# Normed attention: order of a slot's copies, reciprocals and weighted sums

## The edit

The order of four things in a slot is altered, and three entries of the tables. VectorE and ScalarE copy the transposes of pair s - 1 earlier in their slot (VectorE right behind the maxima, ScalarE first of all), ScalarE's projection copies move behind the exponentials, and VectorE's denominators and reciprocals are those of pair s + 1 at the end of slot s instead of those of pair s in its middle. TensorE does the weighted sums in odd slots, one slot later, and with them the copies of the widened reciprocals and the normalisation; it transposes ScalarE's head first. Of the items, V0 moves from slot -5 to slot -1, and the last batch's two output tiles from slots 13 and 14 to 11 and 12.

```diff
-                -6: ("q0a", "q1a"), -5: ("k1ha", "k1la", "V0"), -4: ("k0ha", "k0la", "V1"), -2: ("q0b", "q1b"),
-                -1: ("k1hb", "k1lb"), 0: ("k0hb", "k0lb"), 13: ("O0",), 14: ("O1",)}
-    FIRST, LAST = -20, END + 15
+                -6: ("q0a", "q1a"), -5: ("k1ha", "k1la"), -4: ("k0ha", "k0la", "V1"), -2: ("q0b", "q1b"),
+                -1: ("k1hb", "k1lb", "V0"), 0: ("k0hb", "k0lb"), 13: ("O0",), 14: ("O1",)}
+    LAST_AT = {11: ("O0",), 12: ("O1",)}
+    FIRST, LAST = -20, END + 5
...
-        found = [(b, n) for b in range(B) for n in ITEMS_AT.get(s - PAIRS * b, ())]
+        found = []
+        for b in range(B):
+            at = s - PAIRS * b
+            named = ITEMS_AT.get(at, ()) if b < B - 1 or at < PAIRS else LAST_AT.get(at, ())
+            found += [(b, n) for n in named]
...
                 if 0 <= s + 1 < END:
                     top(s + 1, 0)
                     top(s + 1, 1)
+                if 0 <= s - 1 < END:
+                    turned_back(s - 1)
                 for b, n in items(s):
                     if n[0] in "qk" and not by_scalar(n):
                         unit(b, n)
-                if 0 <= s < END:
-                    denominators(s)
-                if 0 <= s - 1 < END:
-                    turned_back(s - 1)
-                if s % 2 == 1 and 3 <= s <= END + 1:
-                    normalise((s - 3) // 2)
+                if s % 2 == 0 and 4 <= s <= END + 2:
+                    normalise((s - 4) // 2)
...
                     if n[0] == "O":
                         add_out(b, int(n[1]))
+                if 0 <= s + 1 < END:
+                    denominators(s + 1)
...
             for s in range(FIRST, LAST):
+                if 0 <= s - 1 < END:
+                    turned_back(s - 1)
+                if 0 <= s + 1 < END:
+                    exponentials(s + 1, 0)
+                    exponentials(s + 1, 1)
+                if s % 2 == 0 and 4 <= s <= END + 2:
+                    turned_denominators((s - 4) // 2)
                 for b, n in items(s):
                     if n[0] in "qk" and by_scalar(n):
                         unit(b, n)
-                if 0 <= s + 1 < END:
-                    exponentials(s + 1, 0)
-                    exponentials(s + 1, 1)
-                if 0 <= s - 1 < END:
-                    turned_back(s - 1)
-                if s % 2 == 1 and 3 <= s <= END + 1:
-                    turned_denominators((s - 3) // 2)
-                for b, n in due(s, HIGH_AT):
-                    high_part(b, n)
-                for b, n in items(s):
                     if n == "C":
                         turned_context(b)
...
                         values(b, n)
+                for b, n in due(s, HIGH_AT):
+                    high_part(b, n)
...
-                for j in range(2):
+                for j in (1, 0):
                     ge(eng, pt_done[j], g)
...
-                if s % 2 == 0 and 2 <= s <= END:
-                    weighted((s - 2) // 2)
+                if s % 2 == 1 and 3 <= s <= END + 1:
+                    weighted((s - 3) // 2)
```

## The program it belongs to

```python
q = _ln((x @ Wq + bq).reshape(b, s1, H, HD), qn_w, qn_b)      # H = 16 heads of HD = 32
k = _ln(kv[..., :HD], kn_w, kn_b)                             # 240 tokens
k_dca, v_dca = _ln(kv_dca[:, :, 0], kn_dca_w, kn_dca_b), kv_dca[:, :, 1]   # 16 tokens
ctx = _attn(qT, k, v) + DCA_WEIGHT * _attn(qT, k_dca, v_dca)  # softmax(q k / sqrt(HD)) v
return ctx @ Wo + bo
x = x + tanh(g_xattn[1]) * (that, of _layernorm(x))
```

## The kernel as it stood

| | before |
|---|---|
| median of 3 runs | 2596.84 us (2594.59 to 2598.42) |
| the profiled execution | 2597.22 us, span 2595.2 us |
| TensorE busy over the span | 2297.4 us (89%) |
| VectorE, ScalarE, GpSimd busy | 1498.2, 1153.1, 704.5 us (58%, 44%, 27%) |
| mean granted clock | 0.943 |
| first and last score matmul of the stage | 1675.62 and 2149.62 us |

### Profiler output for the unedited kernel

The page is one execution under the profiler, slowest core; times in us unless marked ns, Lnnn a source line. Parts: engine busy times, 40 slices in busy tenths (PEclk is TensorE's granted clock), DMA queues, the critical chain, the costliest instruction groups (busy, mean ns, idle before and its releaser), DMA issues. The chain is left out here.

```text
span 2595.2 us, 39893 instructions
## 1 busy us (share of the span) xinstructions
PE 2297.4 (89%) x13511; PEld 1746.6 (67%) x13511; DVE 1498.2 (58%) x2745; ACT 1153.1 (44%) x2840; POOL 704.5 (27%) x709
## 2 busy tenths in 40 slices
PE   3789999998599899999999994789999766699999
PEld 1456556665399899999999993355555444588887
DVE  5566666665567456666666664456666546435352
ACT  1477666666233145555555551355555442101010
POOL 2122222221206324444444441544443300000000
PEclk9799999998799999999999997889999878899999
DMA  8000000000314558888888875000000003000001
GB/s 300 9 6 6 2 6 5 6 1 1 105 38 48 131 167 235 237 245 244 233 239 235 246 205 160 8 5 5 5 5 1 1 1 146 1 1 0 0 0 65
DMA packets 138650, 217.43 MB, mean 84 GB/s; under 512 B 31000, under 2 KB 85400, under 8 KB 137238
## 3 DMA queue, kind: packets, MB, share of 16 engines
q1 hardware_dynamic: 110752, 165.56, 20.2%
q0 software_dynamic: 27712, 49.50, 9.7%
HBM read 167.74 MB, written 47.25 MB: 83 GB/s over the span
## 5 line engine op out<-in xcount | busy, mean ns | idle before, releaser
L600 ACT ACTIVATE a_P<-a_SC,a_nm 128x256 f32<-128x256 f32 x512 | 236.2, 475 | 124.2 <-DVE a_nm L515 124.2
L1186 POOL DMA_INDIRECT b_y_rows<-b_ysb,b_entry x94 | 175.9, 1871 | 349.1 <-ACT b_ysb L1329 334.4
L515 DVE TENSOR_REDUCE a_nm<-a_SC 128x2 f32<-128x512 f32 x256 | 164.8, 685 | 179.7 <-PE a_SC L745 179.7
L2541 PE MATMUL d_Y<-d_mh,d_xT 128*128 128x512 f32 x1024 | 254.6, 391 | 13.0 <-DVE d_ml L2493 13.0
L1398 DVE TENSOR_TENSOR b_wl<-b_raw,b_wh 128x1472 fp32r<-128x1472 f32 x147 | 243.2, 1681 | 2.7 <-ACT b_wh L1321 2.7
L2541 PEld LDWEIGHTS d_Y<-d_mh,d_xT 128*128 128x128 f32 x1024 | 193.2, 189 | 53.5 <-issue 13.3
L1321 ACT ACTIVATE b_wh<-b_raw 128x1472 fp32r<-128x1472 f32 x147 | 205.2, 1435 | 1.5 <-DMA b_raw<-in_L_ffn_sd 1.4
L2497 DVE SCALAR_TENSOR_TENSOR X<-d_Y,d_gb,X 128x512 f32<-128x512 f32 x128 | 92.9, 751 | 172.0 <-PE d_Y L2541 171.9
L756 PEld LDWEIGHTS a_T<-ident,a_P 128*128 128x128 f32 x1024 | 123.5, 148 | 68.1 <-issue 40.5
L1880 DVE TENSOR_REDUCE c_nm<-c_SC 128x2 f32<-128x480 f32 x128 | 83.4, 652 | 139.0 <-PE c_SC L2141 138.5
L756 PE MATMUL a_T<-ident,a_P 128*128 128x128 f32 x1024 | 148.5, 287 | 13.6 <-DVE a_PT L527 11.9
(11 more groups left out here) (402 smaller groups left out, 5425.5 us busy)
## 6 DMA issues: line engine op xcount, KB each, us to landing
b_raw<-in_L_ffn_wg SPq DMA_DIRECT2D x47, 704.0 KB
b_raw<-in_L_ffn_wu SPq DMA_DIRECT2D x47, 704.0 KB
b_raw<-in_L_ffn_wd SPq DMA_DIRECT2D x47, 512.0 KB
b_raw<-in_L_ffn_wd SPq DMA_DIRECT2D x47, 192.0 KB
table<-st_zeros SPq DMA_DIRECT2D x4, 2048.0 KB
d_M<-table SPq DMA_DIRECT2D x4, 2048.0 KB, 20.6
X<-in_x SPq DMA_DIRECT2D x4, 1024.0 KB, 18.3
b_xn_rows<-b_xg SPq DMA_DIRECT2D x16, 256.0 KB, 2.0
```

The costliest lines, as they stand in the source:

```text
L515: eng.tensor_reduce(nm[:, g % 4, j, :], SC[j][:, :].rearrange("p (t k) -> p t k", t=BT), AX.X, ALU.max, negate=True).then_inc(topped, 1)
L600: e = eng.activation(Pr[:, i, t, :], SC[j][:, t * S:(t + 1) * S], ACT.Exp, bias=nm[:, g % 4, j, t:t + 1], accum_out=den[:, h, t:t + 1])
L1186: eng.indirect_dma_start(out=y_rows, out_offset=bass.IndirectOffsetOnAxis(ap=entry[:, r % ENT, h, 1:2].bitcast(U32), axis=0), in_=ysb[:, v ...
L2541: m = eng.matmul(Y[t % NBANK][:, :], xT[x_][:, k, t * P:(t + 1) * P], w_[:, k, :], start=(i == 0), stop=(i == 3 * KD - 1))
```

## Measured

The edit saved 2.5% of the run time.

| | before | after |
|---|---|---|
| median (runs) | 2597.10 us (8) | 2532.46 us (8; 2530.40 to 2537.75) |
| ratio after / before, 95% interval | | 0.9754 [0.9743, 0.9765] |
| the profiled execution, its span | 2597.22, 2595.2 us | 2536.04, 2534.1 us |
| TensorE, VectorE, ScalarE, GpSimd busy | 2297.4, 1498.2, 1153.1, 704.5 us | 2274.4, 1497.1, 1158.5, 699.7 us |
| mean granted clock | 0.943 | 0.953 |

The change is faster by 64.6 us. The work is the same, and the stage got shorter: by 65.1 us in the traces, of which the span of the profiled execution shows 61.1, because the layers ahead of the stage, which the change doesn't touch, took 4.1 us longer in that one (the stage's first TensorE instruction starts at 1600.84 us instead of 1596.72). In both traces I cut it at the starts of its score matmuls, numbered 0 to 63 after their pair.

What follows compares the result with a forecast made beforehand. TensorE was taken to set the pace in the middle, waits for reciprocals and a copy at the end. Gains of 16 and 8 us at the end, 8 in thin slots and 12 in the middle made 44: 2553 us, range 2530 to 2574.

Steps and rivals of the forecast that it cites:

- 24 us at the end: Stage's end: removing the waits of transposes and sums gives 16 us in six bare slots and 8 in slots 47 to 50.
- 12 in the middle: Middle of the stage, where TensorE sets the pace: 2 us gained from each of six batches, 12 us.
- 8 in the first slots: Thin slots after the first batch, where the weighted sums waited 4.82 us: 8 us gained.
- a ring of scores, maxima and exponentials: Bare slots at the end: what remains is scores, maxima, exponentials, scores; 3.24 us from 2112.89 to 2116.13, estimated 5.0 a slot.
- the slot of 5.0 us: Bare slot at the end after the change: 3.24 us plus scores and handovers, estimated 5.0 us, 2.6 us less than before.
- the product's wait on the output addition stays: Middle: a product still waits (2.49 us before) for its projection bank, as the output addition stands behind long VectorE work.
- Removes the first wait: Odd slots at the end: reciprocals moved to the slot before remove the transposes' 3.20 us wait for the scaled exponentials.
- The thin slots after the first batch: Slots after the first batch, where the weighted sums waited 4.82 us: 8 us gained.
- the last output tiles: Final output tiles, at the end of the stage: they gain nothing.
- The way to slower: Late-freed banks stall TensorE 5 us a batch, middle loses 30, late reciprocals take the rest: near 2605 us; slower 0.03.

## Looking back

### Why the prediction was right in direction and 20 us short

The forecast was 2553 us (2530 to 2574), and the measured time is 2532.5: inside the range, at its lower edge. By parts of the stage, the forecast's 24 us at the end became 29.0, its 12 in the middle 23.0, its 8 in the first slots 6.7, and the lead-in (the stage ahead of its first scores), which it left out, gave 6.2.

**The main cause.** The weighted sums no longer stand at the head of a slot in which the copy they need is still to come (TensorE's waits there were 21.4 us before and none after), and the item V0, one of a batch's two value projections, fills a wait of TensorE. These two moves alone, on the kernel before, took it from 2597.5 to 2550.1 us, 47 of the 65 us. How the 47 divide between the two was not tried. In the changed kernel the middle lost 14.7 us with the sums put back alone and 14.4 with V0 put back alone, together more than the 23.0 that it had gained, so the two do not simply add up; and the wait that V0 fills there, 2.43 us for ScalarE, was one of 0.89 us for VectorE in the kernel before.

The rest is some 17 us. About 14 of it comes at the stage's end from the early reciprocals together with the early copies (the last fifteen slots took 95.10 us with the first two moves alone and 80.71 with all), and about 4 in the lead-in. The reciprocals by themselves, on the kernel before, gave 2596.9 us, nothing; put back alone into the changed kernel they cost 25 us (from a ratio to the kernel before of 0.9754 to 0.9849). That is more than the 14, since they then stood behind VectorE's early copy: from a slot's first maximum to its transposes are 3.74 us there, and 3.16 with reciprocals and copies both in their old order. The last fifteen slots took 104.79 us, longer than those 95.10. VectorE's early copy was not tried by itself.

**The stage's end: the mechanism was right, the size too small.** The forecast was that a bare slot, one with little or no projection work, would fall from 7.6 to 5.0 us, by a ring of scores, maxima and exponentials, for 24 us in all. The last five bare slots took 4.13 to 4.20 us and the last fifteen slots gave 29.0 us. The mis-sized term is what the slot of 5.0 us allowed for scores and handovers. The ring itself, from the first maximum to the end of the exponentials, is 3.24 us in both traces; the scores and handovers around it took 0.89 us, and 1.76 were allowed. From the first score to the first maximum are 1.25 us before (2111.64 to 2112.89) and 0.75 after (2067.19 to 2067.94). Before, the granted clock over the bare slots (2097 to 2143 us, with waits of 2.8 to 3.9 us) was 0.64, and eight transposes took 1.97 us, against 1.09 in the middle of the stage. After, with waits of at most 1.68 us, it was 1.00 from 2058.8 to 2080 us, which is the level of 2.4 GHz:
```profile
2097.00:2143.00 46.00, 26.11 (x170) 17.76 (x170) 18.77 (x59) 17.55 (x65) 4.01 (x15) 0.64 0.00 1
```
is the window of before (busy PE, PEld, DVE, ACT, POOL, then the granted clock), and
```profile
2058.80:2080.00 21.20, 14.10 (x129) 9.47 (x130) 14.88 (x47) 14.42 (x55) 2.68 (x10) 1.00 0.00 1
```
that of after. With only the reciprocals put back, the waits at the end were 2.1 to 3.8 us and the clock 0.68 again. The full clock did not last to the very end: from 2080 to 2088.4 us it was 0.81, and the last batch's first output product took 4.98 us instead of 3.70. The Trainium skill, "TensorE: Matmul & The Clock Gate", section "HAM oscillation — how this bites in real kernels", describes a kernel whose matmuls wait between groups, so that the clock falls back to half and the next group starts slow; this trace agrees, with 0.64 before and 1.00 after.

**The step that failed: "the product's wait on the output addition stays".** A batch has two output products, and VectorE adds the first one's result to the residual stream. The prediction let the second go on waiting 2.49 us for its projection bank, because VectorE's addition still stands behind a long chain of small operations. All the same it counted 2 us gained in each of six batches, 12 in all, without naming a wait that they come from. The wait vanished: no product waits for the addition after the change, and five batches gave 23.0 us, 4.6 each. I looked at the engine that frees the bank and not at the one that asks for it. With the sums in odd slots 1.4 us of TensorE's work moved between the first product and the second, and VectorE's normalisation, with the wait of 1.02 us in front of it, left that slot. The first product and the addition, before:
```profile
1843.90 3.70 PE L2081 MATMUL c_W<-c_wo,c_aT 128*128 128x512 f32 x8
...
1852.34 0.75 DVE L1939 SCALAR_TENSOR_TENSOR X<-c_W,gates,X 128x512 f32<-128x512 f32 x1 [0.16 <-DVE c_lw L97]
```
The first product, the addition and the second product, after:
```profile
1829.39 3.70 PE L2085 MATMUL c_W<-c_wo,c_aT 128*128 128x512 f32 x8
...
1836.03 0.75 DVE L1944 SCALAR_TENSOR_TENSOR X<-c_W,gates,X 128x512 f32<-128x512 f32 x1 [0.16 <-DVE c_lw L97]
...
1837.43 3.60 PE L2085 MATMUL c_W<-c_wo,c_aT 128*128 128x512 f32 x8
```
The addition ends at 1836.78, 0.65 us before the second product starts. Counted from the start of the first product, it ends at 7.39 us instead of 9.19, and TensorE comes to the second product at 8.04 us instead of 6.84. With the sums alone put back to even slots the wait returned (2.00 us) and the middle gave back 14.7 us. V0's move was not in the forecast's sum either.

**"Removes the first wait": true only in company.** The prediction gave the early reciprocals the 3.20 us wait of an odd slot as if it were theirs. Alone they shortened it by 0.35 us, to 2.85, and the transposes then waited for VectorE's copy, which in the kernel before ended 0.09 us ahead of GpSimd. The Trainium skill, "Perfetto Trace Analysis", section "Optimization Strategy", advises to find the gaps, identify the semaphore or semaphores that they wait for, and make those dependencies start sooner or finish faster; here that advice, followed for the one dependency that the trace named, was worth nothing by itself.

**The other terms.** The thin slots after the first batch were forecast at 8 us and the first eight slots gave 6.7; the last output tiles at nothing, measured 0.3. The lead-in, 6.2 us, was not in the sum: V0 back in its old slot costs it 2.9 us, and some 4 us go with ScalarE's order, in which the copies that split off the high parts of the normed projections now stand behind the projection copies (TensorE's wait for ScalarE's copy of the transposed tokens is 9.8 instead of 13.8 us). That last is read from the traces and was not tried by itself.

**The way to slower.** It was that late-freed banks and reciprocals at a slot's end would stall TensorE. The banks cost little: item transposes waited 7.7 us for ScalarE in the whole stage, and 7.4 for ScalarE and VectorE before. The one long wait for the scaled exponentials, 5.71 us where TensorE had nothing else to do, is mostly not the reciprocals' doing: with them back in the middle of the slot it was 4.74 us, since GpSimd does three layer-norm operations first. Behind full slots the reciprocals' place cost nothing: the five batches took 276.46 us with them at the slot's end and 276.25 with them in the middle.

### What to carry to other kernels

A wait in a trace names the releaser that came last; before giving its length to a change, find when the second to last comes, and whether the change moves that one too, because it caps the gain (here 0.35 of 3.20 us). When every engine walks through iterations in a fixed order, try putting a consumer one iteration later than the last copy it needs, and fill an engine's known wait with work from elsewhere: those two moves were 47 of 65 us, and evenness by itself was worth nothing (two neighbouring slots took 13.70 us as 7.95 and 5.75, and 13.69 as 6.57 and 7.12). For a bank shared by several tasks, count the time of the engine that will ask for it as well as that of the engine that frees it.

### What the runs showed of the hardware that was not expected

After the same wait of 2.49 us in the kernel before, the second output product ran in two batches at full speed and in three about 1.7 us longer (two of the five; windows of TensorE with the granted clock third from the end):
```profile
1853.23:1858.60 5.37, 5.37 (x9) 2.07 (x9) 3.09 (x10) 3.13 (x11) 4.98 (x7) 0.68 0.00 0
...
2033.00:2036.60 3.60, 3.60 (x8) 1.41 (x8) 3.09 (x10) 2.72 (x11) 3.29 (x6) 1.00 0.01 2
```
In the first the granted clock fell after the wait, in the second it did not. Equal waits of TensorE do not cost the same each time, and a wait can cost more than its own length: 2.49 us of idle time and 1.7 us of slower work.
